# A last pass with a ring of sixteen tiles instead of eight, half of them in SBUF that held mixing weights

## The chip, the cores and the metric

The kernel runs on the 8 cores of one Trainium2 chip, each with its own SBUF, PSUM, five engines (TensorE, ScalarE, VectorE, GpSimd, SyncE) and 16 DMA engines. Image i (of 4) belongs to cores 2i and 2i+1; each of the two writes one half of the output rows. The cores don't talk to each other. The metric is the device time of one execution, in microseconds, set by the slowest core. Before the change it is 2883.62 us, the median of 3 runs (2883.14 to 2885.16).

## What is computed

Two residual layers on x of shape (4, 512, 512, 64): group norm and windowed attention, then group norm and a spectral convolution that keeps 32 x 17 Fourier modes and mixes their 64 channels by a complex 64 x 64 matrix each.

```python
x = x + attention_8x8(_gn(x), modulator, w_qkv, b_qkv, w_proj, b_proj)
# layer 1, on v = _gn(x):
spec = rfftn(v over h, w)                   # norm='forward'
xs   = fftshift(spec)[32 middle rows, 17 columns]
conv = einsum('bimn,mnio->bomn', xs, W_real + 1j * W_imag)
x    = x + irfftn(conv placed back among zeros)
```

## The kernel before

A **strip** is 8 image rows of 512 pixels and 64 channels, laid out as 128 partitions of 2048 floats (ROW), 1 MiB. An image has 64 strips; a core writes 32 of them.

Four passes follow each other, each a block of its own with a barrier of all engines behind it. `pass1` reads the image for the statistics of the first norm. `pass2` does the attention strip by strip, stores the new x (x1) of the core's half to DRAM (the last four strips stay in the ring `xs`), and stores y1, the transform along the width. `pass3` finishes the forward transform, takes the statistics of the second norm, mixes the modes and turns them back. `pass4`, the last pass, makes the inverse transform and adds it to x1.

**pass3.** The mixing weights w_mix are 32 blocks of [128, 17 x 64] floats, moved in 8 **quads** of four blocks (2176 KB). Quads 0 and 1 are loaded into `early_w` during pass2. SP then loads quads 2 to 5 into `late_w`, waits for the forward transform (`h_ps`), loads four x1 tiles into `shared`, which held y1 until then, and loads quads 6 and 7 where quads 0 and 1 were, each once TensorE has consumed that quad (`m_ps` counts the quads, L926). TensorE mixes quad by quad (L983 to L994): 17 x 4 matmuls with a 128 x 64 weight load each for 2 columns. SP's part (L925 to L943):

```python
for g in range(EARLY, HELD):                # quads 2 to 5
    load_weights(g)
sp.wait_ge(h_ps, 1)
for i in range(4):                          # units 1, 3, 5, 7
    sp.dma_start(shared[:, ROW * i:ROW * (i + 1)], x1[order[2 * i + 1]])...
for g in range(HELD, QUADS):                # quads 6 and 7
    sp.wait_ge(m_ps, g - HELD + 1)
    load_weights(g)
```

**pass4.** The 32 output strips, here called units u = 0 to 31 in the order of `output_order`, go in pairs. For every group of 8 strips of one half TensorE first makes **lines** (the inverse transform along the height, L1131), which ScalarE and VectorE copy to the tile `lines`. For a pair TensorE makes 8 banks of output (L1150); VectorE adds each onto the x1 tile in place (L1183, `y_ok` counts the adds), and SP stores the tile. Between the pairs of the first 16 units TensorE makes the lines of the second 16. The tiles form a ring of 8: even units in `xs`, odd ones in `shared` (`output_tile`). SP runs through the units in order (L1108 to L1116): it waits for the adds of u, stores u, waits until the store of u-2 has landed, and reloads that tile with the x1 of unit u+6. Every wait on SP holds back all that stands behind it.

Of the kernel before, what the change touches and what calls it, by code (L numbers as in the profile page):

```python
# [13 lines left out]
C = 64  # L14
W = 512
P = 128
NH = 4
HD = C // NH
PS = 8
N = PS * PS  # L20
M1, M2 = 32, 17
# [5 lines left out]
ROW = PS * 2 * E  # L27
# [4 lines left out]
MQ = 4  # L32
QUADS = M1 // MQ
EARLY = 2
HELD = 6
EVEN = 2 * ((M2 + 1) // 2)
EPS = 1e-5
CORES = 8
# [68 lines left out]
def program(nc, ext, out, H):  # L107
    S = H // PS
    HB = min(P, H)
    HQ = H // HB  # L110
    ctx = ExitStack()
    with ctx:
        def sb(stack, name, shape, dt=F32):
            return stack.enter_context(nc.sbuf_tensor(name, shape, dt))

        def sem(name):
            return ctx.enter_context(nc.semaphore(name))

# [21 lines left out]
        x1_loaded = [sem(f"x1_loaded{i}") for i in range(8)]  # L140
        pass1(nc, ext, stats1, ones, group_avg, shared, k, consts, xt_loaded, S)
        pass2(nc, ext, x1, y1, stats1, sqsum, ones, xs, shared, early_w, k, consts, late_consts, xt_loaded, w_loaded,
              y_loaded, S)
        with ExitStack() as late:
            back = sb(late, "back", [P, C, KW])
            pass3(nc, ext, x1, y1, sqsum, group_avg, shared, early_w, k, late_consts, w_loaded, y_loaded, x1_loaded, back, H)
            pass4(nc, ext, x1, xs, shared, k, x1_loaded, back, out, H)


def image(s, S):  # L150
# [15 lines left out]
    return order  # L166


def output_tile(xs, shared, u):

    i = u // 2 % 4
    if u % 2:
        return shared[:, ROW * i:ROW * (i + 1)].rearrange("p (r q c) -> p r q c", r=PS, c=C)
    return xs[:, i].rearrange("p r i a c -> p r (i a) c")


def pass1(nc, ext, stats1, ones, group_avg, shared, k, consts, xt_loaded, S):

    TB = 4
    PE_PARTS = 3  # L180
# [148 lines left out]
def pass2(nc, ext, x1, y1, stats1, sqsum, ones, xs, shared, early_w, k, consts, late_consts, xt_loaded, w_loaded,  # L329
# [15 lines left out]
    HQ = S * PS // min(P, S * PS)  # L345
    MODE_ROWS = ((0, EVEN), (EVEN, KW - EVEN))
    y1v = y1.rearrange("(s r e) k c -> s r k e c", r=2, e=4)
# [529 lines left out]
            join(pool)  # L877


def pass3(nc, ext, x1, y1, sqsum, group_avg, shared, early_w, k, late_consts, w_loaded, y_loaded, x1_loaded, back, H):  # L880

    HB = min(P, H)
    HQ = H // HB
    NB = 8
    PARTS = [(n, min(n + NB, M2)) for n in range(0, M2, NB)]
    yt = shared[:, 0:HQ * KW * C].rearrange("p (q k c) -> p q k c", q=HQ, c=C)
    with ExitStack() as c:
        sb = lambda n, shape, dt=F32: c.enter_context(nc.sbuf_tensor(n, shape, dt))  # L890
# [6 lines left out]
        late_w = sb("late_w", [P, (HELD - EARLY) * MQ, M2, C])  # L897
# [7 lines left out]
        sem = lambda n: c.enter_context(nc.semaphore(n))  # L905
# [6 lines left out]
        m_ps, m_ok, b_ps = sem("p3_m_ps"), sem("p3_m_ok"), sem("p3_b_ps")  # L912
# [4 lines left out]

        def weights(g):

            at = g % HELD  # L920
            whole, at = (early_w, at) if at < EARLY else (late_w, at - EARLY)
            return whole[:, MQ * at:MQ * (at + 1)]

        @block.sync
        def _(sp):  # L925
            def load_weights(g):  # L926
                sp.dma_start(weights(g).rearrange("p m n o -> p m (n o)"),
                             ext["w_mix"][MQ * g:MQ * (g + 1)].rearrange("m p e -> p m e")).then_inc(w_loaded[g], 16)
# [8 lines left out]
            for i in range(4):  # L937
                sp.dma_start(shared[:, ROW * i:ROW * (i + 1)], x1[order[2 * i + 1]]).then_inc(x1_loaded[4 + i], 16)
            for g in range(HELD, QUADS):

                sp.wait_ge(m_ps, g - HELD + 1)
                load_weights(g)

        @block.tensor
        def _(pe):
# [61 lines left out]
        def _(act):  # L1007
# [62 lines left out]
            dve.wait_ge(back_dve, len(PARTS))  # L1070


def pass4(nc, ext, x1, xs, shared, k, x1_loaded, back, out, H):


    HB = min(P, H)
# [1 line left out]
    PAIRS = 8  # L1078
    CG = 8
    GC = C // CG  # L1080
    TB = 8
    YB = 6
    with ExitStack() as c:  # L1083
        sb = lambda n, shape, dt=F32: c.enter_context(nc.sbuf_tensor(n, shape, dt))
        lines = sb("lines", [P, 2, HB // 2, C])
        ready = sb("p4_ready", [P, 1])
        inv_h, inv_w = k["inv_h"], k["inv_w"]
        bank = lambda n: c.enter_context(nc.psum_tensor(n, [P, 512], F32))
        l_bank = [bank(f"p4_l{i}") for i in range(2)]
        y_bank = [bank(f"p4_y{i}") for i in range(YB)]  # L1090
        sem = lambda n: c.enter_context(nc.semaphore(n))
        stored = [sem(f"p4_stored{i}") for i in range(TB)]
# [5 lines left out]
        order = output_order(H)  # L1098
        COUNT = len(order)

        def slot(u):

            return u // 2 % 4 + 4 * (u % 2)

        @block.sync
        def _(sp):
            flat = lambda u: output_tile(xs, shared, u).rearrange("p r q c -> p (r q c)")
            for u in range(COUNT):  # L1108

                sp.wait_ge(y_ok, 8 * (u // 2) + 7 + u % 2)  # L1110
                sp.dma_start(out[order[u]], flat(u)).then_inc(stored[slot(u)], 16)
# [5 lines left out]
            for t in range(TB):  # L1117
                sp.wait_ge(stored[t], (COUNT // TB) * 16)

        @block.tensor  # L1120
        def _(pe):
# [47 lines left out]
        @block.vector  # L1169
        def _(dve):  # L1170
            for g in range(GC):
                dve.wait_ge(l_ps, g + 1)
                move_lines(nc.vector.tensor_copy, 0, g, 1, l_second)
            for pair in range(PAIRS * BLOCKS):
                for i in range(4):
                    for later in range(2):
                        u, n = 2 * pair + later, 8 * pair + 2 * i + later
                        loads = u // TB + later
                        if i == 0 and loads:
                            dve.wait_ge(x1_loaded[slot(u)], 16 * loads)  # L1180
                        dve.wait_ge(y_ps, n + 1)
                        at = output_tile(xs, shared, u)[:, :, i, :]
# [63 lines left out]
```

## Time and profile before

| | us |
|---|---|
| median of 3 runs | 2883.62 |
| the profiled execution, device time | 2900.72 |
| its span on core 3, the slowest | 2898.9 |
| spans of the 8 cores | 2867.0 to 2898.9 |
| last pass on core 3: first store issued | 2716.70 |

The profile is of one execution, on core 3. Its pages give, per engine, busy time and what it waited for; tables by stage give busy time of each engine, the clock granted to TensorE (1.0 is 2.4 GHz, 0.50 is 1.2 GHz), the share of time in which the core's 16 DMA engines were busy, and what they moved. A row of the order of time names the start, the length, the engine, the line and what was written from what. SPq is SyncE's queue, which issues all DMAs here; the time of such a row is that of the issue, not of the transfer.

### The profile page before, as it was taken

What the parts mean: (1) busy time and instruction counts of PE and PEld (TensorE: products, weight loads), DVE (VectorE), ACT (ScalarE), POOL (GpSimd) and SP (SyncE); (2) the same over time, 40 slices, a digit from 0 to 9 for tenths busy, and PEclk for the clock granted to TensorE, in tenths of its full rate; (3) what the DMA queues carried; (4) which work ended last, traced back from release to release, by engine and by line L of the source; (5) the groups of instructions that cost most, each with busy time, mean ns of one, the idle gap of its engine ahead of it and who ended that gap; (6) DMA issues with size and microseconds to landing.
All of it is one profiled execution on the core that took longest, in us unless ns stands there. A gap on an engine that the chain in (4) does not pass through costs nothing. (4 is left out here: it accounts for less than half of the span.)

```text
span 2898.9 us, 147349 instructions; the slowest of 8 cores (2867.0 to 2898.9 us)
## 1 busy us (share of the span) xinstructions
PE 2764.8 (95%) x64006; PEld 2057.9 (71%) x64006; DVE 2141.3 (74%) x2871; ACT 1969.3 (68%) x5092; POOL 1463.6 (50%) x2052
## 2 busy tenths in 40 slices
PE   8997999999999999999999999999999999988875
PEld 1116787877777877788777777877777877867532
DVE  8985777777778777788777777777777877860443
ACT  5655777777777777777777777777777777760200
POOL 0003555666666666666666666666666666650000
PEclk8888889999999999999999999999999999995655
DMA  9992212111111111111122222222222222117499
GB/s 304 338 321 100 79 64 79 64 64 64 64 64 64 64 64 64 64 64 64 64 78 93 93 93 93 93 93 92 93 93 92 93 92 92 49 52 261 156 329 327
DMA packets 68440, 331.09 MB, mean 114 GB/s; under 512 B 26132, under 2 KB 27028, under 8 KB 31448
## 3 DMA queue, kind: packets, MB, share of 16 engines
q1 hardware_dynamic: 67800, 321.66, 31.9%
q8 instruction: 511, 8.37, 1.2%
q14 instruction: 129, 1.06, 0.1%
HBM read 254.26 MB, written 67.37 MB: 111 GB/s over the span
## 5 line engine op out<-in xcount | busy, mean ns | idle before, releaser
L825 POOL TENSOR_SCALAR k_heads<-k_sb,head_mask 128x256 f32<-128x256 f32 x1024 | 477.0, 478 | 906.8 <-ACT k_sb L685 906.8
L650 ACT ACTIVATE probs<-turn_bank 128x512 f32<-128x512 f32 x1024 | 557.2, 595 | 199.9 <-PE turn_bank L545 187.7
L737 DVE TENSOR_REDUCE peak<-score_banks 128x16 f32<-128x1024 f32 x512 | 622.4, 1216 | 24.9 <-PE score_banks L529 24.1
L741 DVE TENSOR_TENSOR shifted<-score_banks,peak 128x1024 f32<-128x1024 f32 x512 | 626.9, 1224 | 17.5
L529 PEld LDWEIGHTS score_banks<-k_heads,q_sb 32*64 32x64 f32 x16384 | 448.9, 133 | 195.9 <-issue 194.8
L529 PE MATMUL score_banks<-k_heads,q_sb 32*64 32x128 f32 x16384 | 576.6, 276 | 6.0 <-DVE shifted L741 3.2
L676 ACT ACTIVATE v_diag<-yv_bank 64x128 f32<-64x128 f32 x2048 | 554.3, 271 | 26.4 <-PE yv_bank L514 8.4
L545 PE MATMUL turn_bank<-ident,shifted 128*128 128x128 f32 x4096 | 564.9, 281 | 0.0
L545 PEld LDWEIGHTS turn_bank<-ident,shifted 128*128 128x128 f32 x4096 | 442.7, 141 | 89.3 <-issue 89.2
L780 DVE TENSOR_TENSOR xs<-qk_banks,xs 128x256 f32<-128x256 f32 x512 | 217.4, 425 | 314.4 <-ACT k_sb L685 271.8
L859 POOL TENSOR_TENSOR shared<-shared,mod_cur 128x512 f32<-128x512 f32 x256 | 325.4, 1272 | 231.5 <-DVE sum_sq L805 231.5
L685 ACT ACTIVATE k_sb<-qk_banks,b_in 128x256 f32<-128x256 f32 x512 | 243.7, 476 | 289.2 <-DVE q_sb L764 289.2
L840 POOL TENSOR_TENSOR folded<-xs 128x256 f32<-128x256 f32 x512 | 362.2, 728 | 8.5 <-DVE xs L780 8.5
L563 PE MATMUL value_bank<-probs,v_diag 128*32 128x64 f32 x16384 | 339.0, 223 | 6.6 <-issue 5.4
L514 PE MATMUL yv_bank<-w_v,shared 128*128 128x128 f32 x2048 | 316.6, 278 | 13.5 <-POOL shared L859 13.2
L755 DVE TENSOR_TENSOR heads<-value_bank,inv_sum 128x256 f32<-128x256 f32 x512 | 217.5, 425 | 149.7 <-ACT inv_sum L664 149.7
L850 POOL TENSOR_TENSOR sum_sq<-sum_sq,sq 128x512 f32<-128x512 f32 x256 | 327.3, 1278 | 1.1 <-ACT sq L695 1.1
L572 PE MATMUL value_bank<-probs,ones_diag 128*32 128x256 f32 x4096 | 321.2, 382 | 4.3 <-issue 4.3
L498 PE MATMUL qk_banks<-shared,w_qk 64*64 64x128 f32 x8192 | 324.1, 273 | 1.1 <-issue 1.1
L563 PEld LDWEIGHTS value_bank<-probs,v_diag 128*32 128x32 f32 x16384 | 254.9, 110 | 96.6 <-issue 94.9
L514 PEld LDWEIGHTS yv_bank<-w_v,shared 128*128 128x128 f32 x2048 | 272.8, 194 | 14.2 <-issue 14.2
L764 DVE TENSOR_SCALAR q_sb<-qk_banks,b_q 128x256 f32<-128x256 f32 x512 | 243.2, 475 | 21.8 <-PE qk_banks L498 21.8
(120 smaller groups left out, 2572.8 us busy)
## 6 DMA issues: line engine op xcount, KB each, us to landing
p_x<-in_x SPq DMA_DIRECT2D x64, 1024.0 KB, 7.1
shared<-in_x_t SPq DMA_DIRECT2D x64, 1024.0 KB, 5.0
xs<-in_x SPq DMA_DIRECT2D x64, 1024.0 KB, 5.1
x<-xs SPq DMA_DIRECT2D x28, 1024.0 KB, 4.4
shared<-x SPq DMA_DIRECT2D x16, 1024.0 KB, 17.1
out<-xs SPq DMA_DIRECT2D x16, 1024.0 KB, 18.4
out<-shared SPq DMA_DIRECT2D x16, 1024.0 KB, 18.6
xs<-x SPq DMA_DIRECT2D x12, 1024.0 KB, 16.5
```

What stands on the lines that cost most here:

```text
L514: last = nc.tensor.matmul(yv_bank[:, (2 + q) * P:(3 + q) * P], tok, w_v[:], start=True, stop=True)
L529: last = nc.tensor.matmul(score_banks[64 * half:64 * half + 64, o:o + P], q_sb[rows, t % 4, pair % 2, pair // 2, :], k_heads[rows, t % 4, ...
L545: last = nc.tensor.transpose(turn_bank[u][:, o:o + P], shifted[:, t % 2, g, UP * u + j].rearrange("p h n -> p (h n)"), ident[:])
L563: nc.tensor.matmul(value_bank[o:o + 32, pair * N:pair * N + N], v_diag[:, t % NC, 2 * pair + g, ab].rearrange("p h k -> p (h k)"), probs[: ...
L650: nc.scalar.activation(probs[:, t % 2, UP * u:UP * u + UP].rearrange("p a g h n -> p (a g h n)"), turn_bank[u][:], ACT.Exp)\
L676: last = nc.scalar.activation(dst[:, :, odd, :, h, :], src[:, :, h], ACT.Copy)
L737: nc.vector.tensor_reduce(peak[:, t % 2, :], rows, axis=AX.X, op=ALU.max).then_inc(peak_ok, 1)
L741: nc.vector.tensor_tensor(shifted[:, t % 2].rearrange("p g w h n -> p (g w h) n"), rows, peak[:, t % 2, :].unsqueeze(2).to_broadcast([P, C ...
L825: last = nc.gpsimd.tensor_scalar(k_heads[:, c % 4, :, :, h, :].rearrange("p o w n -> p (o w) n"), k_sb[:, c % 2].rearrange("p o w n -> p ( ...
L840: last = nc.gpsimd.tensor_tensor(folded[:, eo, rows].rearrange("p r i c -> p (r i) c"), side(0), side(1), op)
L850: nc.gpsimd.tensor_tensor(sum_sq[:], sum_sq[:], sq[:, g % 2, :], ALU.add).then_inc(sum_ok, 1)
L859: nc.gpsimd.tensor_tensor(part, part, mod_cur[:].unsqueeze(1).to_broadcast([P, WG, N]), ALU.add)\
```

## The change

The ring grows from 8 tiles to 16 (TILES). Units 0 to 7 of each 16 lie as before; units 8 to 11 lie in `early_w`, and 12 to 15 in the second half of `room`, which is the former `late_w`, now allocated for both passes. `lines` is no longer a tile of its own: it lies in the first half of `room`. Mixing's quads 6 and 7 go where quads 2 and 3 were, not 0 and 1. SP therefore waits in pass3 for quads 2 and 3 to be consumed ahead of them, then loads units 8 to 11 and, once quads 4 and 5 are consumed, units 12 to 15. In pass4 a store of u-2 is followed by the load of unit u+14, and only 16 units are reloaded. VectorE waits for a load for every unit but the four of `xs` that pass2 left in place. `stored` and `x1_loaded` have 16 semaphores each.

```diff
+def output_tile(tiles, u):
+    xs, shared, early_w, room = tiles
+    v = u % TILES
+    if v < 8 and v % 2 == 0:
+        return xs[:, v // 2].rearrange("p r i a c -> p r (i a) c")
+    if v < 8:
+        whole, at = shared[:], v // 2
+    elif v < 12:
+        whole, at = early_w[:].rearrange("p m n o -> p (m n o)"), v - 8
+    else:
+        whole, at = room[:, 2 * MQ:].rearrange("p m n o -> p (m n o)"), v - 12
+    return whole[:, ROW * at:ROW * (at + 1)].rearrange("p (r q c) -> p r q c", r=PS, c=C)
...
         def weights(g):
-            at = g % HELD
-            whole, at = (early_w, at) if at < EARLY else (late_w, at - EARLY)
+            at = g if g < HELD else g - HELD + EARLY
+            whole, at = (early_w, at) if at < EARLY else (room, at - EARLY)
...
             for g in range(HELD, QUADS):
-                sp.wait_ge(m_ps, g - HELD + 1)
+                sp.wait_ge(m_ps, g - HELD + EARLY + 1)
                 load_weights(g)
+            for u in range(8, 12):
+                load_x1(u)
+            sp.wait_ge(m_ps, HELD)
+            for u in range(12, 16):
+                load_x1(u)
...
-        lines = sb("lines", [P, 2, HB // 2, C])
-        ready = sb("p4_ready", [P, 1])
+        lines = tiles[3][:, 0:2 * MQ].rearrange("p m n o -> p (m n o)")[:, 0:HB * C].rearrange("p (b h c) -> p b h c", b=2, c=C)
...
-                if v >= 0 and v + TB < COUNT:
-                    sp.wait_ge(stored[slot(v)], (v // TB + 1) * 16)
-                    sp.dma_start(flat(v), x1[order[v + TB]]).then_inc(x1_loaded[slot(v)], 16)
+                if v >= 0 and v + TILES < COUNT:
+                    sp.wait_ge(stored[v % TILES], (v // TILES + 1) * 16)
+                    sp.dma_start(flat(v), x1[order[v + TILES]]).then_inc(x1_loaded[v % TILES], 16)
...
-                        loads = u // TB + later
+                        kept = u % TILES < 8 and not later
+                        loads = u // TILES + (0 if kept else 1)
```

In pass3 SP's queue stood so before (w_mix are the weights, x is x1 in DRAM, `shared<-y` loads y1; the semaphores in brackets are what the instruction waits for):

```order
L931 DMA shared<-y 128x2176
L927 DMA late_w<-in_w_mix 128x4x1088 x4
L938 DMA shared<-x 128x2048 [waits p3_h_ps]
L938 DMA shared<-x 128x2048 x3
L927 DMA early_w<-in_w_mix 128x4x1088 [waits p3_m_ps] x2
```

And stands so now:

```order
L942 DMA shared<-y 128x2176
L938 DMA room<-in_w_mix 128x4x1088 x4
L950 DMA shared<-x 128x2048 [waits p3_h_ps]
L950 DMA shared<-x 128x2048 x3
L938 DMA room<-in_w_mix 128x4x1088 [waits p3_m_ps] x2
L950 DMA early_w<-x 128x2048 x4
L950 DMA room<-x 128x2048 [waits p3_m_ps]
L950 DMA room<-x 128x2048 x3
```

Eight loads of x1 have come behind the last two weight loads, which now wait for a higher count of consumed quads.

The end of SP's queue in pass4 before, from the last reloads on:

```order
L1111 DMA out<-xs 128x2048 [waits p4_y_ok]
L1116 DMA xs<-x 128x2048 [waits p4_stored3]
L1111 DMA out<-shared 128x2048 [waits p4_y_ok]
L1116 DMA shared<-x 128x2048 [waits p4_stored7]
L1111 DMA out<-xs 128x2048 [waits p4_y_ok]
L1111 DMA out<-shared 128x2048 [waits p4_y_ok]
L1111 DMA out<-xs 128x2048 [waits p4_y_ok]
L1111 DMA out<-shared 128x2048 [waits p4_y_ok]
L1111 DMA out<-xs 128x2048 [waits p4_y_ok]
L1111 DMA out<-shared 128x2048 [waits p4_y_ok]
```

And now:

```order
L1126 DMA out<-xs 128x2048 [waits p4_y_ok]
L1131 DMA room<-x 128x2048 [waits p4_stored14]
L1126 DMA out<-shared 128x2048 [waits p4_y_ok]
L1131 DMA room<-x 128x2048 [waits p4_stored15]
L1126 DMA out<-xs 128x2048 [waits p4_y_ok]
L1126 DMA out<-shared 128x2048 [waits p4_y_ok]
L1126 DMA out<-xs 128x2048 [waits p4_y_ok]
L1126 DMA out<-shared 128x2048 [waits p4_y_ok]
L1126 DMA out<-xs 128x2048 [waits p4_y_ok]
L1126 DMA out<-shared 128x2048 [waits p4_y_ok]
L1126 DMA out<-early_w 128x2048 [waits p4_y_ok] x4
L1126 DMA out<-room 128x2048 [waits p4_y_ok] x4
```

The last reload stood ahead of 6 stores and now stands ahead of 14.

## Rows read from the trace of the kernel before

**Rows 1.** Spans and mean granted clock of the cores.

```profile
core 3: 2898.9 us, clock 0.928
```

**Rows 2.** Waits, 2560 to 2899 us: total us, times, longest us.

```profile
DVE shared L1183 <- DMA shared<-x: 63.0, 12, 6.4
...
PE p_y L1150 <- DVE shared L1183: 38.9, 11, 4.8
```

**Rows 3.** Stages: length, busy us by engine, then PEclk, DMA share, GB/s.

```profile
2735.00:2760.00 25.00, 20.67 (x136) 9.75 (x135) 13.22 (x22) 4.24 (x5) 0.00 (x0) 0.64 0.99 337
2760.00:2800.00 40.00, 31.99 (x117) 14.81 (x119) 14.52 (x24) 6.12 (x6) 0.00 (x0) 0.50 0.99 327
2800.00:2850.00 50.00, 32.46 (x65) 16.83 (x63) 19.37 (x32) 0.00 (x0) 0.00 (x0) 0.50 1.00 332
2850.00:2885.00 35.00, 23.57 (x46) 11.55 (x43) 13.07 (x22) 0.00 (x0) 0.00 (x0) 0.50 1.00 348
```

**Rows 4.** DMA issues, 2560 to 2899 us: count, size, median us to landing.

```profile
shared<-x SPq DMA_DIRECT2D x16, 1024.0 KB, 17.1
out<-xs SPq DMA_DIRECT2D x16, 1024.0 KB, 18.4
...
xs<-x SPq DMA_DIRECT2D x12, 1024.0 KB, 16.5
...
early_w<-in_w_mix SPq DMA_DIRECT2D x2, 2176.0 KB, 28.9
```

**Rows 5.** SP's issues in order of time: start us, us, line, what.

```profile
2625.88 11.36 SPq L938 DMA_DIRECT2D shared<-x  x4
2640.02 7.64 SPq L927 DMA_DIRECT2D early_w<-in_w_mix  x2
2716.70 0.36 SPq L1111 DMA_DIRECT2D out<-xs  x1
...
2725.75 0.33 SPq L1111 DMA_DIRECT2D out<-xs  x1
...
2868.25 0.33 SPq L1116 DMA_DIRECT2D shared<-x  x1
```

**Rows 6.** TensorE in order of time: start us, us, line, what.

```profile
2632.56 14.67 PE L991 MATMUL p_mix<-mixed_in,early_w 128*64 128x2 f32 x272 [4.24 <-DVE mixed_in L1062]
...
2676.77 14.75 PE L991 MATMUL p_mix<-mixed_in,early_w 128*64 128x2 f32 x272
...
2717.81 7.20 PE L1150 MATMUL p_y<-lines,inv_w 34*128 34x512 f32 x16
2724.94 1.93 PE L1131 MATMUL p_l<-inv_h,back 128*34 128x64 f32 x32
```

**Rows 7.** Stretches of 5 us in the columns of rows 3.

```profile
2640.00:2645.00 5.00, 5.00 (x98) 5.00 (x98) 0.00 (x0) 0.00 (x0) 0.00 (x0) 0.50 1.00 320
...
2670.00:2675.00 5.00, 4.71 (x90) 4.62 (x90) 0.00 (x0) 0.00 (x0) 0.00 (x0) 0.50 0.74 299
...
2680.00:2685.00 5.00, 5.00 (x100) 5.00 (x98) 0.00 (x0) 0.00 (x0) 0.00 (x0) 0.50 0.00 0
...
2710.00:2715.00 5.00, 4.96 (x16) 2.40 (x16) 3.30 (x6) 0.00 (x0) 0.00 (x0) 0.63 0.02 3
...
2875.00:2880.00 5.00, 5.00 (x13) 2.76 (x11) 2.29 (x4) 0.00 (x0) 0.00 (x0) 0.50 1.01 388
2880.00:2885.00 5.00, 2.46 (x4) 0.66 (x3) 1.56 (x3) 0.00 (x0) 0.00 (x0) 0.50 1.02 372
2885.00:2890.00 5.00, 1.31 (x2) 0.00 (x0) 2.71 (x5) 0.00 (x0) 0.00 (x0) 0.50 0.94 383
```

**Rows 8.** The same columns: core 7, core 0 and core 1, in that order.

```profile
2855.00:2860.00 5.00, 0.00 (x0) 0.00 (x0) 0.00 (x0) 0.00 (x0) 0.00 (x0) 0.50 0.98 333
...
2860.00:2865.00 5.00, 2.76 (x4) 0.50 (x2) 2.30 (x4) 0.00 (x0) 0.00 (x0) 0.50 1.02 424
...
2860.00:2865.00 5.00, 2.04 (x2) 0.49 (x2) 4.16 (x7) 0.00 (x0) 0.00 (x0) 0.50 0.96 398
```

More of the change, by code:

```diff
@@ L35 @@
 HELD = 6
+TILES = 16
 EVEN = 2 * ((M2 + 1) // 2)
@@ L139, in program @@
         y_loaded = [sem(f"y_loaded{i}") for i in range(HQ)]
-        x1_loaded = [sem(f"x1_loaded{i}") for i in range(8)]
+        x1_loaded = [sem(f"x1_loaded{i}") for i in range(TILES)]
         pass1(nc, ext, stats1, ones, group_avg, shared, k, consts, xt_loaded, S)
@@ L145, in program @@
             back = sb(late, "back", [P, C, KW])
-            pass3(nc, ext, x1, y1, sqsum, group_avg, shared, early_w, k, late_consts, w_loaded, y_loaded, x1_loaded, back, H)
-            pass4(nc, ext, x1, xs, shared, k, x1_loaded, back, out, H)
+            room = sb(late, "room", [P, (HELD - EARLY) * MQ, M2, C])
+            tiles = (xs, shared, early_w, room)
+            pass3(nc, ext, x1, y1, sqsum, group_avg, tiles, k, late_consts, w_loaded, y_loaded, x1_loaded, back, H)
+            pass4(nc, ext, x1, tiles, k, x1_loaded, back, out, H)
 def image(s, S):
@@ L166, in output_order @@
     return order
[L169 to L174, printed above, removed]
+def output_tile(tiles, u):
[10 more added lines that the diff above has]
+    return whole[:, ROW * at:ROW * (at + 1)].rearrange("p (r q c) -> p r q c", r=PS, c=C)
 def pass1(nc, ext, stats1, ones, group_avg, shared, k, consts, xt_loaded, S):
@@ L877, in _, with pass3 @@
             join(pool)
-def pass3(nc, ext, x1, y1, sqsum, group_avg, shared, early_w, k, late_consts, w_loaded, y_loaded, x1_loaded, back, H):
+def pass3(nc, ext, x1, y1, sqsum, group_avg, tiles, k, late_consts, w_loaded, y_loaded, x1_loaded, back, H):
     HB = min(P, H)
@@ L887, in pass3 @@
     PARTS = [(n, min(n + NB, M2)) for n in range(0, M2, NB)]
+    xs, shared, early_w, room = tiles
     yt = shared[:, 0:HQ * KW * C].rearrange("p (q k c) -> p q k c", q=HQ, c=C)
@@ L896, in pass3 @@
         mixed_in = sb("mixed_in", [P, M1, M2, 2])
-        late_w = sb("late_w", [P, (HELD - EARLY) * MQ, M2, C])
         mixed = sb("mixed", [P, M2, M1])
@@ L936, in _, with load_x1 @@
             order = output_order(H)
-            for i in range(4):
-                sp.dma_start(shared[:, ROW * i:ROW * (i + 1)], x1[order[2 * i + 1]]).then_inc(x1_loaded[4 + i], 16)
+            def load_x1(u):
+                sp.dma_start(output_tile(tiles, u).rearrange("p r q c -> p (r q c)"), x1[order[u]]).then_inc(x1_loaded[u], 16)
+            for u in range(1, 8, 2):
+                load_x1(u)
             for g in range(HELD, QUADS):
-                sp.wait_ge(m_ps, g - HELD + 1)
+                sp.wait_ge(m_ps, g - HELD + EARLY + 1)
                 load_weights(g)
+            for u in range(8, 12):
+                load_x1(u)
+            sp.wait_ge(m_ps, HELD)
+            for u in range(12, 16):
+                load_x1(u)
         @block.tensor
@@ L1070, in _, with pass4 @@
             dve.wait_ge(back_dve, len(PARTS))
-def pass4(nc, ext, x1, xs, shared, k, x1_loaded, back, out, H):
+def pass4(nc, ext, x1, tiles, k, x1_loaded, back, out, H):
     HB = min(P, H)
@@ L1080, in pass4 @@
     GC = C // CG
-    TB = 8
     YB = 6
@@ L1091, in pass4 @@
         sem = lambda n: c.enter_context(nc.semaphore(n))
-        stored = [sem(f"p4_stored{i}") for i in range(TB)]
+        stored = [sem(f"p4_stored{i}") for i in range(TILES)]
         l_ps, l_first, l_second = sem("p4_l_ps"), sem("p4_l_first"), sem("p4_l_second")
@@ L1099, in pass4 @@
         COUNT = len(order)
-        def slot(u):
-            return u // 2 % 4 + 4 * (u % 2)
         @block.sync
         def _(sp):
-            flat = lambda u: output_tile(xs, shared, u).rearrange("p r q c -> p (r q c)")
+            flat = lambda u: output_tile(tiles, u).rearrange("p r q c -> p (r q c)")
             for u in range(COUNT):
                 sp.wait_ge(y_ok, 8 * (u // 2) + 7 + u % 2)
-                sp.dma_start(out[order[u]], flat(u)).then_inc(stored[slot(u)], 16)
+                sp.dma_start(out[order[u]], flat(u)).then_inc(stored[u % TILES], 16)
                 v = u - 2
-                if v >= 0 and v + TB < COUNT:
-                    sp.wait_ge(stored[slot(v)], (v // TB + 1) * 16)
-                    sp.dma_start(flat(v), x1[order[v + TB]]).then_inc(x1_loaded[slot(v)], 16)
-            for t in range(TB):
-                sp.wait_ge(stored[t], (COUNT // TB) * 16)
+                if v >= 0 and v + TILES < COUNT:
+                    sp.wait_ge(stored[v % TILES], (v // TILES + 1) * 16)
+                    sp.dma_start(flat(v), x1[order[v + TILES]]).then_inc(x1_loaded[v % TILES], 16)
+            for t in range(TILES):
+                sp.wait_ge(stored[t], (COUNT // TILES) * 16)
         @block.tensor
@@ L1177, in _ @@
                         u, n = 2 * pair + later, 8 * pair + 2 * i + later
-                        loads = u // TB + later
+                        kept = u % TILES < 8 and not later
+                        loads = u // TILES + (0 if kept else 1)
                         if i == 0 and loads:
-                            dve.wait_ge(x1_loaded[slot(u)], 16 * loads)
+                            dve.wait_ge(x1_loaded[u % TILES], 16 * loads)
                         dve.wait_ge(y_ps, n + 1)
-                        at = output_tile(xs, shared, u)[:, :, i, :]
+                        at = output_tile(tiles, u)[:, :, i, :]
                         nc.vector.tensor_tensor(at, y_bank[n % YB][:].rearrange("p (r c) -> p r c", c=C), at, ALU.add)\
```

## Prediction

> **What bounds the kernel now.** I began with the span of each core: core 3 ends last, at 2898.9 us [rows 1], so every time below is core 3's unless another is named. The profiled execution took 2900.72 us; the 1.8 us around the span are not touched.
>
> Next the waits of the last 340 us, since the change edits nothing ahead of mixing. VectorE, which adds the second layer onto the x1 tiles in the last pass, waited 63.0 us for reloads into shared, in 12 waits, and TensorE waited 38.9 us for VectorE's adds [rows 2]. So TensorE's pauses are handed on from the DMAs.
>
> Then the busy time by stage. From 2735 to 2885 us the 16 DMA engines are 0.99 to 1.00 busy at 337, 327, 332 and 348 GB/s [rows 3]. Weighted with their 25, 40, 50 and 35 us that is 335 GB/s. TensorE is busy 20.7 of 25 us in the first of these rows and 32.5 of 50 in the third. The last pass is bound by DMA throughput, not by the delay of one store and reload: a store takes 18.4 us to land and a load 16.5 to 17.1 [rows 4], but several overlap and the engines never pause.
>
> What the pass moves: 32 stores, half of them out of xs, and 24 reloads (12 into xs, 12 of the 16 into shared; the other 4 go out during mixing), each 1024 KB [rows 4], which is 1.049 MB. That is 56 tiles.
>
> **What the change takes out of the pass.** With 16 tiles in the ring only units 16 to 31 are reloaded: 16 loads instead of 24, so 48 tiles instead of 56. Eight tiles are 8.39 MB; at 335 GB/s they take **25.0 us**. Nothing else in the pass changes its bytes. The pass starts as before: the first store goes out at 2716.70 and the third, of the next pair, at 2725.75 [rows 5]; from the third on SP issues store, reload, store, reload in the old pattern, and the DMA engines should be full from there in both kernels.
>
> **What it moves into mixing.** Two weight loads (quads 6 and 7) wait for quads 2 and 3 to be consumed, not 0 and 1, and eight x1 loads follow them on SP. Mixing runs from 2632.56, its last two quads from 2676.77 [rows 6]: six quads in 44.2 us, 7.37 us each. So quads 2, 3 and 5 end at about 2654.7, 2662.0 and 2676.8.
> In the kernel before, quad 6's load goes out at 2640.02 [rows 5], and the queue drains inside 2670 to 2675, where the DMA share is 0.74, so at about 2673.7; from then on the engines rest (0.00 and 0.02 busy at 2680 and 2710) [rows 7]. The two weight loads are the last in that queue; at 2176 KB each [rows 4], 2.23 MB, they take 6.65 us apiece, so all ahead of them is done at about 2660.4. The new issue at 2654.7 is still before that: the queue has no gap, quad 6 lands at about 2667 and quad 7 at about 2674. They are wanted at 2676.8 and 2684.1, margins of some 10 us. **Cost of the later weight loads: nothing**; the cover is what still stands in the queue, and without it the price is the lateness itself. Its upper bound is the time to land that the two loads have now, 28.9 us [rows 4], from 2654.7: 2683.6, so 6.8 us late. It can't gain, as mixing never waits for weights now. I take 0, because that 28.9 us was spent behind a fuller queue.
>
> The first four extra loads (into early_w, free after quad 1) go out behind quad 7's at 2662 and more; SP needs 11.36 us for four such issues with a full queue [rows 5]. They follow quad 7's bytes, 2674 to 2686. The other four (into room, free after quad 5) go out from 2676.8 and land by about 2699. The first store is at 2716.70, so the resting stretch of 41 us takes 25.0 us of loads with some 17 us to spare. SP holds nothing else there, and it leaves the stage by about 2688, ahead of TensorE's end of mixing near 2692. **Cost of the eight loads: nothing.** If that cover is gone, each tile that is still on its way at 2716.70 costs 3.1 us.
>
> Could the transfers slow the mixing? With the engines 1.00 busy TensorE issues 98 matmuls in 5 us, with the engines at rest 98 to 100 [rows 7]. The clock granted is 0.50 (1.2 GHz) in both. No cost.
>
> **What is late next in the last pass.** TensorE: a pair takes 7.20 us and the line group behind it 1.9 us at 1.2 GHz [rows 6], so 9.1 for the first eight pairs and 7.2 for the others: the last pair is ready about 7 x 9.1 + 8 x 7.2 = 121 us after the first, at 2838. The DMA queue, full from 2725.75, then still has about 10 of its 46 tiles to move. So TensorE has over 30 us of slack, and DMA stays the bound to the end, at 2725.75 + 46 x 3.13 + the landing.
>
> **Stores without loads.** The old order ends on 6 stores with no reload behind them, the new one on 14, so 8 more tiles move in a stores-only stretch. That price isn't shown alone by the trace; the nearest rows are the old ends of cores. After its last reload (2868.25 [rows 5]) core 3 moves 388, 372 and 383 GB/s [rows 7], so 8.39 MB take 22.0 us instead of 25.0: a gain of 3.0. Core 7, which ends first, while others still load, shows 333 [rows 8]: a gain of 0. Below nothing: the lowest row at full share in the coarse table, 327, costs 0.6 us. I take **2.0 us**, nearer to core 3, since core 3 is what is timed and its neighbours are as near to their own ends as they were.
> Cores 0 and 1 moved 424 and 398 GB/s in one and the same 5 us of stores [rows 8]. The Trainium skill (HBM Reference, Specifications (TRN2)) gives an effective 358 GB/s to each core when both cores of a domain stream; by that figure the stores-only stretch would give 8.39/0.358 = 23.4 us, a gain of 1.6 and not 2.0. These rows are above that figure in the stretch; which cores share a domain no row here shows.
>
> The other edits (16 semaphores instead of 8 to wait for at the end, the lines held in room's first half, two allocations dropped) add no transfer and no engine instruction to the path; I take 0.
>
> **Sum.** 25.0 + 2.0 = 27.0 us out of the profiled execution: 2900.72 - 27.0 = 2873.7. The median of the runs shown is 2883.62, 17 us under the profiled one; the last pass moves the same bytes there, so I take off the same: **2856.6, rounded to 2857 us**.
>
> **Rivals.**
> A. The weights come late after all. For it: each is issued 14.7 us later than now. Against: the margins of 10 us. At its bound of 6.8 us: 2863.4.
> B. The change doesn't hide what it says it hides: the extra loads reach into the last pass, because the queue is slower than counted or SP is held. If the four into room all fall there: 4 x 3.13 = 12.5 us are lost, 2869. If all eight do, 25 us are lost: 2882, no change. Against it: 41 us of rest in [rows 7].
> C. The pass runs faster than counted: 14 stores at the 411 GB/s that is the mean of cores 0 and 1 [rows 8] take 35.7 us, not 43.8, a gain of 8.1 over the bare 25.0: 2850.5, and a little less where the old end had gaps.
> D. Slower: quads 6 and 7 stall the mixing by more than the pass gains. It is one mechanism, the two weight loads' time from issue to landing. TensorE stalls from the point where that exceeds 22 us (2676.8 - 2654.7), and the kernel turns slower by over 0.2% where it exceeds 22 + 27 + 6 = 55 us. At twice the 28.9 us of now, 57.8, the stall is 35.7 us: 2857 + 35.7 = 2892. Against it: nothing in the queue ahead is new.
>
> **How the numbers follow.** Forecast, 2851 to 2863: 0.78. A (to 2864): 0.07. B: 0.06, of which 0.02 end within no change. C beyond the forecast's low end: 0.05. D: 0.02. A gain lost to something not named: 0.02. The measurement can tell about 0.2% (5.8 us) from no change. Faster 0.78 + 0.07 + 0.04 + 0.05 = 0.94, same 0.02 + 0.02 = 0.04, slower 0.02. The range holds the forecast, A and most of C and of B's smaller half: 2848 to 2866.
>
> **What would show it.** In the new profile: DMA busy through 2675 to about 2699 where it rested; no wait of TensorE in mixing; VectorE's 63.0 us wait for reloads nearly gone, and TensorE's for VectorE's adds too; TensorE and VectorE finished some 30 us before the end, the chain ending in plain stores; DMA share still 1.00 from the third store to the end at 335 GB/s or more. It would be wrong if TensorE waited for weights in mixing, if the DMA share in the last pass fell under 0.95, or if the stores-only stretch ran under 300 GB/s.

## The result, and the profile after

The changed kernel took 0.9913 of the time of the kernel before, with a 95% interval of 0.9885 to 0.9942. On the median before of 2883.62 us that is 2858.5 us, 25 us less. Its three undisturbed runs took 2854.44, 2857.96 and 2864.32 us. The forecast was 2857 us with a range of 2848 to 2866.

The profiled run is the one of 2857.96 us. Its slowest core is core 4, and all rows here are core 4's unless another is named.

```profile
core 4: 2856.1 us, clock 0.952
```

For mixing, SP's issues, in the columns of [rows 5], show the later weight loads (room<-in_w_mix) and the eight loads behind them, and then the last pass: its first three stores, the last reload, and the last four stores in a row.

```profile
2637.01 7.73 SPq L938 DMA_DIRECT2D room<-in_w_mix  x2
2644.78 2.49 SPq L950 DMA_DIRECT2D early_w<-x  x4
2658.98 2.15 SPq L950 DMA_DIRECT2D room<-x  x4
...
2698.95 0.34 SPq L1126 DMA_DIRECT2D out<-xs  x1
...
2699.55 0.34 SPq L1126 DMA_DIRECT2D out<-shared  x1
...
2707.99 0.33 SPq L1126 DMA_DIRECT2D out<-xs  x1
...
2802.03 0.33 SPq L1131 DMA_DIRECT2D room<-x  x1
...
2816.58 10.04 SPq L1126 DMA_DIRECT2D out<-room  x4
```

TensorE in order of time answers to [rows 6]. The quads of mixing follow one another with no DMA named as releaser, and the last pass ends in one unpaused stretch and a last pair of matmuls at 2816.52.

```profile
2615.04 14.68 PE L1012 MATMUL p_mix<-mixed_in,early_w 128*64 128x2 f32 x272 [4.24 <-DVE mixed_in L1083]
...
2644.40 29.05 PE L1012 MATMUL p_mix<-mixed_in,room 128*64 128x2 f32 x540
...
2757.00 46.41 PE L1165 MATMUL p_y<-room,inv_w 34*128 34x512 f32 x110 [2.44 <-ACT room L1176]
...
2816.52 2.04 PE L1165 MATMUL p_y<-room,inv_w 34*128 34x512 f32 x2 [2.82 <-DVE room L1199]
```

From the start of mixing to the first store there are 83.9 us (2615.04 to 2698.95); before there were 84.1 (2632.56 to 2716.70, [rows 5, 6]). So the change cost nothing there on these two cores. Short stretches, in the columns of [rows 7], show where the moved loads run, and two holes (0.26 and 0.86) at the start of the pass.

```profile
2650.00:2655.00 5.00, 5.00 (x98) 5.00 (x98) 0.00 (x0) 0.00 (x0) 0.00 (x0) 0.50 1.01 341
...
2675.00:2680.00 5.00, 3.07 (x126) 2.83 (x119) 2.34 (x3) 2.37 (x3) 0.00 (x0) 0.82 0.89 370
2680.00:2685.00 5.00, 3.93 (x83) 3.77 (x82) 2.35 (x3) 2.35 (x3) 0.00 (x0) 0.66 0.04 13
...
2705.00:2710.00 5.00, 5.00 (x40) 2.53 (x38) 2.73 (x5) 0.86 (x1) 0.00 (x0) 0.50 0.26 106
...
2725.00:2730.00 5.00, 5.00 (x42) 3.15 (x42) 2.12 (x4) 2.07 (x2) 0.00 (x0) 0.50 0.86 247
```

The loads are done at about 2680, 19 us ahead of the first store, and the DMA engines still rest in between (0.04). The stages of the pass answer to [rows 3]: three with loads and stores mixed, and one in which stores stand alone once the last reloads have landed (2815.66 by the chain below).

```profile
2710.00:2735.00 25.00, 25.00 (x130) 11.36 (x128) 14.96 (x24) 5.33 (x6) 0.00 (x0) 0.50 0.99 316
2735.00:2760.00 25.00, 22.56 (x176) 12.57 (x174) 17.12 (x28) 8.37 (x8) 0.00 (x0) 0.77 1.00 328
2760.00:2803.00 43.00, 43.00 (x101) 30.79 (x98) 29.73 (x47) 0.00 (x0) 0.00 (x0) 0.50 0.98 330
2803.00:2850.00 47.00, 10.28 (x19) 4.79 (x18) 9.25 (x15) 0.00 (x0) 0.00 (x0) 0.50 1.01 360
```

The DMA engines are still the bound: 0.98 to 1.01 in each of these stages. In the last one TensorE is busy 10.28 of 47 us. The waits of the pass answer to [rows 2].

```profile
DVE room L1199 <- DMA room<-x: 12.1, 4, 5.4
...
PE p_y L1165 <- DVE room L1199: 5.3, 2, 2.8
```

Before, VectorE waited 63.0 us for reloads into shared and another 19.2 for those into xs:

```profile
DVE xs L1183 <- DMA xs<-x: 19.2, 9, 2.6
```

Of these 82.2 us 12.7 are left, 12.1 of them for room and 0.6 for early_w, and TensorE's 38.9 us are 5.3. The chain that ended last (start, us, what) shows where these 12.1 come from: the last reload waits for its store, and VectorE for the reload. That is over at 2820; the last 36 us of the core are stores.

```profile
2783.90 18.11 DMA out<-room
2802.01 0.02 issue
2802.03 13.63 DMA room<-x
2815.66 0.02 issue
2815.68 3.08 DVE room L1199 x5
```

One measure serves all experiments below. In every profile it is, for each core, the time from the issue of its second store to its last instruction, and then the mean of the eight cores; below it is called the time in the pass. For core 4 after, that is 2856.1 - 2699.55 = 156.5 us; for core 3 before, 2898.9 - 2717.30 = 181.6. It leaves out what the stages ahead of the pass happen to take in a run. The column beside it is the same mean, from the issue of the last reload.

| kernel | tiles moved in the pass | second store to end, us | last reload to end, us | time against before, with 95% interval |
|---|---|---|---|---|
| before | 56 | 181.8 | 31.0 | 1 |
| after | 48 | 155.5 | 54.3 | 0.9913 (0.9885 to 0.9942) |
| after_again | 48 | 153.1 | 54.6 | 0.9907 (0.9891 to 0.9922) |
| twelve | 52 | 168.2 | 43.4 | 0.9963 (0.9941 to 0.9985) |
| ring_alone | 56 | 181.9 | 47.0 | 1.0005 (0.9986 to 1.0024) |
| ring18 | 46 | 146.5 | 61.3 | 0.9895 (0.9877 to 0.9913) |
| weights_behind | 48 | 154.9 | 55.0 | 0.9932 (0.9914 to 0.9950) |
| no_reload | 32 | 101.6 | - | 0.9769 (0.9733 to 0.9805) |
| early16 | 48 | 154.1 | 54.3 | 0.9908 (0.9892 to 0.9925) |
| ring18_plain | 46 | 147.4 | 61.2 | 0.9893 (0.9874 to 0.9913) |
| late_fill | 48 | 154.6 | 54.4 | 0.9891 (0.9835 to 0.9948) |
| ring18_now | 46 | 150.4 | 63.2 | 0.9870 (0.9834 to 0.9907) |

The pass lost 26.3 us per core (181.8 - 155.5). The ratios of the last two kernels have wide intervals, and I compare these two by the pass alone.

The cores of one profile fall into two groups by how the pass starts. On cores 1 to 3 of the changed kernel TensorE was granted 1.00 between the first and the third store, and these are 4.8 us apart; on the other five it was granted 0.50, and they are 9 us apart. The first group needs 153.1 us in the pass, the second 156.9. Before, the groups (cores 2, 5 and 7, and the rest) needed 179.5 and 183.1. So the change takes 26.4 us from one and 26.2 from the other, and the 26.3 don't hang on how many cores are in which group.

### The profile page after: what moved, and what is told of

It is laid out like the page before. It is cut to its first block and busy times, and to the rows that moved or that the text cites. A ratio compares the mean times of both kernels' runs of the same rounds, so it can differ in the third digit from the quotient of the medians.

```text
span 2856.1 us, 147353 instructions; the slowest of 8 cores (2834.0 to 2856.1 us)
## 1 busy us (share of the span) xinstructions
PE 2707.3 (95%) x64006; PEld 2040.1 (71%) x64006; DVE 2140.7 (75%) x2871; ACT 1961.7 (69%) x5092; POOL 1463.6 (51%) x2052
## 5 line engine op out<-in xcount | busy, mean ns | idle before, releaser
L748 DVE TENSOR_REDUCE peak<-score_banks 128x16 f32<-128x1024 f32 x512 | 622.6, 1216 | 26.4 <-PE score_banks L540 26.0
L574 PEld LDWEIGHTS value_bank<-probs,v_diag 128*32 128x32 f32 x16384 | 252.7, 109 | 97.4 <-issue 96.2
```

The costliest lines, as they stand in the source:

```text
L574: nc.tensor.matmul(value_bank[o:o + 32, pair * N:pair * N + N], v_diag[:, t % NC, 2 * pair + g, ab].rearrange("p h k -> p (h k)"), probs[: ...
L748: nc.vector.tensor_reduce(peak[:, t % 2, :], rows, axis=AX.X, op=ALU.max).then_inc(peak_ok, 1)
```

## The experiments

The first four ask whether the gain is bytes taken out of the pass. The rival is depth: with a ring of 16 tiles a store and its reload have more time before VectorE needs the tile, and that alone might be the gain. All edits are to the changed kernel.

**after_again** is the changed kernel unedited, beside the next three.

> The changed kernel once more, beside the others of this group. Theory (bytes): the last pass is bound by DMA throughput, so eight tiles fewer in it give 25 us, and the stores that stand alone at its end 1 to 2 more: 26 us less than before, a ratio of 0.991. From the second store to the end a core needed 181.8 us before and 155.5 in the first profile of the changed kernel, on the mean of its cores; the same again here. Rival (depth): the ring's depth is what counts, as a tile's store and its reload follow each other; it gives the same number here and is told apart by the kernels beside it.

Measured: 153.1 us in the pass, ratio 0.9907. So the pass repeats within 2.4 us, and a difference of 2 us between two profiles says little. Part of it is the groups: five cores start early here, three in the first profile.

**twelve** has a ring of 12 tiles: four extra loads in mixing in place of eight, 52 tiles moved. The last two hunks adapt the counts of semaphores, since 32 units don't divide by 12.

```diff
-TILES = 16
+TILES = 12
...
-            sp.wait_ge(m_ps, HELD)
-            for u in range(12, 16):
-                load_x1(u)
...
-                sp.wait_ge(stored[t], (COUNT // TILES) * 16)
+                sp.wait_ge(stored[t], len(range(t, COUNT, TILES)) * 16)
...
-                        kept = u % TILES < 8 and not later
+                        kept = u % TILES < 8 and u % TILES % 2 == 0
```

> Half the dose: a ring of 12, with units 8 to 11 loaded during mixing and 12 to 15 not. The last pass then moves 52 tiles, against 56 before and 48 in the changed kernel. Bytes: four tiles at 3.1 us, and four more stores that stand alone: 13 us less than before, some 2871 us, and 13 more than the changed kernel; from the second store to the end 168 to 169 us. Depth: 12 tiles already take a chain of one store and one reload (18.4 + 16.8 us) off the path, so nearly the whole gain, some 2860 us.

Measured: 168.2 us, 13.6 less than before, half of the change's 26.3. The stages of its core 4 run full, at the same rates as the change's.

```profile
2735.00:2760.00 25.00, 17.59 (x54) 8.51 (x50) 6.47 (x12) 2.04 (x2) 0.00 (x0) 0.50 0.99 327
...
2820.00:2850.00 30.00, 11.89 (x22) 5.32 (x20) 9.24 (x15) 0.00 (x0) 0.00 (x0) 0.50 1.01 354
```

**ring_alone** keeps the ring of 16 but loads no tile more in mixing: units 8 to 15 are loaded in the pass itself, so 56 tiles move as before.

```diff
-            for u in range(8, 12):
-                load_x1(u)
-
-            sp.wait_ge(m_ps, HELD)
-            for u in range(12, 16):
-                load_x1(u)
...
-                v = u - 2
-                if v >= 0 and v + TILES < COUNT:
-
-                    sp.wait_ge(stored[v % TILES], (v // TILES + 1) * 16)
-                    sp.dma_start(flat(v), x1[order[v + TILES]]).then_inc(x1_loaded[v % TILES], 16)
+                w = u + 6
+                if 8 <= w < COUNT:
+                    if w >= TILES:
+                        sp.wait_ge(stored[w % TILES], w // TILES * 16)
+                    sp.dma_start(flat(w), x1[order[w]]).then_inc(x1_loaded[w % TILES], 16)
```

> The ring of 16 without the loads during mixing: units 8 to 15 are loaded inside the last pass, one behind each store, so the pass moves its 56 tiles of before. Bytes: no gain, within 3 us of the kernel before, 2882 to 2887 us, second store to end 179 to 183 us, DMA share 1.00. Depth: the gain of the changed kernel, some 2859 us, since no reload waits for a young store any more.

Measured: 181.9 us and a ratio of 1.0005. The deeper ring without fewer bytes gives nothing, and the depth rival falls. The stages of its core 1 show the DMA engines as full, at the rates of [rows 3].

```profile
2735.00:2760.00 25.00, 23.37 (x108) 10.12 (x104) 11.00 (x17) 4.54 (x5) 0.00 (x0) 0.50 0.99 329
2760.00:2800.00 40.00, 29.94 (x112) 14.05 (x112) 14.90 (x24) 4.10 (x4) 0.00 (x0) 0.50 1.00 328
2800.00:2840.00 40.00, 26.11 (x49) 13.05 (x50) 15.91 (x26) 0.00 (x0) 0.00 (x0) 0.50 1.00 333
```

**ring18** goes on in the change's direction: two more tiles in a buffer of their own, loaded in the rest ahead of the first store, so 46 tiles move. It also reloads the first two tiles early, as in early16 below.

```diff
-TILES = 16
+TILES = 18
...
-    xs, shared, early_w, room = tiles
+    xs, shared, early_w, room = tiles[:4]
...
+    if v >= 16:
+        return tiles[4][:, ROW * (v - 16):ROW * (v - 15)].rearrange("p (r q c) -> p r q c", r=PS, c=C)
...
+        extra = sb("extra", [P, 2 * ROW])
+        tiles = tiles + (extra,)
...
+            for u in range(16, TILES):
+                sp.dma_start(flat(u), x1[order[u]]).then_inc(x1_loaded[u], 16)
...
-                v = u - 2
-                if v >= 0 and v + TILES < COUNT:
+                for v in (0, 1) if u == 1 else (u - 2,) if u > 3 else ():
+                  if v + TILES < COUNT:
```

> Further the same way: a ring of 18, two tiles more in SBUF that mixing leaves free, loaded at the very start of the last pass, where the DMA engines rest until the first store; and the first two tiles are reloaded as soon as their stores have landed, not behind the next pair's adds. Bytes: two tiles at 3.1 us are 6.3 us, and the hole behind the first two stores (share 0.26 in 5 us) closes, some 3 us: 9 us less than the changed kernel, near 2850 us, a ratio to before of 0.988. TensorE, which needs some 121 us from the first store to the last pair, isn't yet the bound at 146 us. Depth: no gain over the changed kernel.

Measured: 146.5 us, 6.6 less than after_again and 9.0 less than after. Two tiles alone were expected to give 6.3, tiles and hole together 9, so these two profiles of the changed kernel don't settle whether the hole was worth anything; early16 and ring18_plain below take the two edits apart.

The next three take the steps of the sum apart: the weights' margin, the slack of TensorE, and the hole at the start of the pass.

**weights_behind** puts four extra loads ahead of the two late weight loads.

```diff
+            sp.wait_ge(m_ps, EARLY)
+            for u in range(8, 12):
+                load_x1(u)
             for g in range(HELD, QUADS):

                 sp.wait_ge(m_ps, g - HELD + EARLY + 1)
                 load_weights(g)
-            for u in range(8, 12):
-                load_x1(u)
```

> The cover of the weight loads taken away: units 8 to 11 go out ahead of quads 6 and 7, as soon as quad 1 is consumed, so four tiles (12.5 us) stand between them and the queue's end. Counted from the traces of the changed kernel: y, four quads and four tiles are 14.2 MB, drained some 44 us after the y load; then four tiles, 12.5 us, then quad 6, 6.65 us: it lands some 2 to 4 us after TensorE has consumed quad 5, and quad 7 about when it is wanted. Theory (queue): one wait of TensorE in mixing of 2 to 4 us, the kernel 2 to 4 us slower than the changed one. Rival (weights have more slack, or land in another order): no wait, no difference. Rival (starved behind other loads): a wait of 13 us or more.

Measured: mixing waited for weights on every core, 1.28, 5.20, 0.95, 4.92, 1.46, 3.27, 3.83 and 2.52 us, 2.9 in the mean; in the change none waited. TensorE of core 1 shows it ahead of the last two quads (272 matmuls).

```profile
2649.44 14.51 PE L1013 MATMUL p_mix<-mixed_in,room 128*64 128x2 f32 x267
2669.15 14.68 PE L1013 MATMUL p_mix<-mixed_in,room 128*64 128x2 f32 x272 [5.20 <-DMA room<-in_w_mix]
```

Four tiles take some 12.3 us at the 341 GB/s of mixing (4 x 1.049 MB), and 2.9 of these are seen: by this estimate the margin is about 9.4 us, where I had counted 10 (7 to 11 from core to core). The trace of the change has it directly: on core 4 the two late weight loads, issued at 2637.01 and 2644.35, landed 14.0 and 13.1 us later, some 8 and 9 us ahead of TensorE's need for them (at 7.37 us a quad from 2615.04). The ratio, 0.9932, is higher than the change's, though the intervals overlap.

**no_reload** takes the sixteen reloads out of the pass, which leaves 32 stores; the second half of the output is then not the one wanted.

```diff
-                v = u - 2
-                if v >= 0 and v + TILES < COUNT:
-
-                    sp.wait_ge(stored[v % TILES], (v // TILES + 1) * 16)
-                    sp.dma_start(flat(v), x1[order[v + TILES]]).then_inc(x1_loaded[v % TILES], 16)
...
-                        if i == 0 and loads:
+                        if i == 0 and u < TILES and loads:
                             dve.wait_ge(x1_loaded[u % TILES], 16 * loads)
+                        if i == 0 and u >= TILES:
+                            dve.wait_ge(stored[u % TILES], 16)
```

> What comes next once the reloads are gone: units 16 to 31 are not loaded again, their adds go onto what the first 16 stores have left in the tiles (this leaves out the sixteen reloads, so the values of the second half are not those wanted); VectorE waits for a tile's store instead. Bytes alone: 32 tiles at 3.1 us, 100 us from the second store to the end. TensorE as the next bound, as worked out from its pairs at 1.2 GHz: the last pair 121 us after the first store, and its two stores some 8 us: 128 us from the second store to the end, 26 less than the changed kernel, near 2830 us, with holes in the DMA share. If TensorE is granted 2.4 GHz there, as in two pairs of the changed kernel: nearer to 100.

Measured: 101.6 us. TensorE has become the bound. The stages of the slowest core, 5, show TensorE busy without a pause and the DMA engines at 0.57 and 0.79, but for 20 us in which they are full and move 382 GB/s.

```profile
2710.00:2730.00 20.00, 20.00 (x144) 10.05 (x142) 13.77 (x23) 5.82 (x6) 0.00 (x0) 0.66 0.57 224
2730.00:2750.00 20.00, 17.56 (x188) 9.70 (x185) 18.71 (x32) 8.89 (x9) 0.00 (x0) 1.00 1.01 382
2750.00:2800.00 50.00, 50.00 (x120) 37.36 (x121) 37.21 (x58) 0.00 (x0) 0.00 (x0) 0.51 0.79 320
```

TensorE in order of time on the same core tells why this is not more: a pair is 7.20 us at first, 3.83 in the 20 us with a granted clock of 1.00 (2.4 GHz), and in the unpaused end 54.36 us for eight pairs, 6.8 each.

```profile
2714.62 7.20 PE L1160 MATMUL p_y<-room,inv_w 34*128 34x512 f32 x16
...
2732.96 3.83 PE L1160 MATMUL p_y<-room,inv_w 34*128 34x512 f32 x16
2736.72 1.09 PE L1141 MATMUL p_l<-inv_h,back 128*34 128x64 f32 x32
...
2749.82 54.36 PE L1160 MATMUL p_y<-room,inv_w 34*128 34x512 f32 x128 [2.44 <-ACT room L1171]
```

The cores differ. On cores 0 to 2 all eight pairs that have lines behind them ran at 2.4 GHz, and the pass took 95.5 to 97.4 us; on the other five it took 103.1 to 106.4. On cores 0 and 1 the DMA engines were busy 0.98 or more as well until some 10 to 16 us from the end, so there the two bounds nearly meet.

**early16** fills the first hole: the first two tiles are reloaded right behind the first two stores and not behind the second pair's.

```diff
-                v = u - 2
-                if v >= 0 and v + TILES < COUNT:
+                for v in (0, 1) if u == 1 else (u - 2,) if u > 3 else ():
+                  if v + TILES < COUNT:
```

> One of the two edits of the ring of 18 alone: 16 tiles as in the changed kernel, the first two tiles reloaded as soon as their stores have landed. If the hole behind the first two stores is worth what its idle share says, 3 us less than the changed kernel. If reloads that start there only move slowly, as the first cores of the ring of 18 suggest (share 1.00 at 170 GB/s), no difference.

Measured: 154.1 us, between the two runs of the change. The first 25 us of its core 1 are full (1.00) where after_again's core 1 had 0.88. The rate rose only from 296 to 315 GB/s, because at full share it sometimes fell, as to 206 and 220. First the stretch of after_again, then those of early16.

```profile
2695.00:2720.00 25.00, 25.00 (x130) 11.59 (x126) 13.87 (x23) 6.17 (x6) 0.00 (x0) 0.50 0.88 296
```

```profile
2700.00:2725.00 25.00, 25.00 (x247) 13.58 (x246) 25.00 (x43) 11.31 (x11) 0.00 (x0) 1.00 1.00 315
...
2717.50:2720.00 2.50, 2.50 (x16) 1.37 (x13) 2.50 (x5) 2.12 (x2) 0.00 (x0) 1.00 1.07 220
2720.00:2722.50 2.50, 2.50 (x40) 1.48 (x39) 2.50 (x6) 0.11 (x1) 0.00 (x0) 1.00 0.99 206
```

So a full share is not a rate. The change has such stretches too (290 GB/s at 1.01 on core 4, 2710 to 2715). Why the rate falls there stays open.

**ring18_plain** is ring18 with the change's own order of reloads: its diff is ring18's, as shown, without the last hunk.

> The other edit alone: a ring of 18 with two tiles loaded at the start of the last pass, reloads in the order of the changed kernel. Bytes: two tiles at 3.1 us and two more stores that stand alone: 6 to 7 us less than the changed kernel, 146 to 149 us from the second store to the end. If the two edits need each other, less than 4.

Measured: 147.4 us, 5.7 under after_again and 8.1 under after, around the 6 to 7 expected for two tiles. Mixed, its core 4 runs at the change's rate; in its longer end of stores it moves 374 GB/s in the mean, which is 362 (2805 to 2825), 356 (to 2835) and 419 (to 2845).

```profile
2720.00:2795.00 75.00, 72.59 (x336) 39.97 (x334) 45.85 (x72) 12.35 (x12) 0.00 (x0) 0.52 1.00 332
...
2800.00:2845.00 45.00, 28.29 (x67) 19.93 (x63) 22.20 (x35) 0.00 (x0) 0.00 (x0) 0.50 1.01 374
```

With ring18 it has the shortest pass that computes the whole output. Over the whole run both are under the kernel before by about 1.1%, but their intervals overlap the change's, so that they beat the change is shown in the pass alone.

**late_fill** moves four of the eight extra loads from behind the fifth quad to the start of the pass's own block, after mixing.

```diff
-            sp.wait_ge(m_ps, HELD)
-            for u in range(12, 16):
-                load_x1(u)
...
+            for u in range(12, TILES):
+                sp.dma_start(flat(u), x1[order[u]]).then_inc(x1_loaded[u], 16)
```

> Units 12 to 15 are not loaded during mixing but at the very start of the last pass, some 19 us ahead of its first store. If the rest of the DMA engines between the end of mixing and the first store hides four tiles too (12.5 us), no difference from the changed kernel within 2 us, and 153 to 156 us from the second store to the end. If only mixing hides them: up to 12 us slower, 165 us from the second store to the end.

Measured: 154.6 us, no difference. Its core 2 issues them at 2680.34 and the first store at 2703.06; the two 10 us stretches between show the loads run and end in the rest.

```profile
2680.00:2690.00 10.00, 5.35 (x156) 4.96 (x158) 3.86 (x4) 3.86 (x4) 0.00 (x0) 0.91 0.72 256
2690.00:2700.00 10.00, 8.64 (x118) 7.08 (x115) 6.22 (x8) 4.16 (x4) 0.00 (x0) 0.67 0.40 168
```

So there is room for four tiles even behind mixing; that they ran during mixing is not what the gain hangs on.

**ring18_now** is ring18_plain with the reloads of a pair right behind its own two stores, so that SP waits for those to land before anything else is issued.

```diff
-                v = u - 2
-                if v >= 0 and v + TILES < COUNT:
+                for v in (u - 1, u) if u % 2 else ():
+                  if v + TILES < COUNT:
```

> The ring of 18 with every reload moved up: behind each pair's two stores SP waits for them to land and reloads both tiles, ahead of the next pair's stores. If the early holes in the DMA share (0.2 to 0.6 behind the first two stores) cost their idle share: 3 us less than the ring of 18 in the changed kernel's order, 143 to 145 us from the second store to the end. If SP's waits now leave the queue too short, the DMA share of the pass falls under 0.95 and it is slower than that ring, 150 us or more. If what moves is set by the bytes alone, 147 us as before.

Measured: 150.4 us, 3.0 more than ring18_plain with the same bytes. On its core 4 the DMA engines are no longer full; in the same stretch all eight cores have 0.87 to 0.94, where ring18_plain has 0.99 to 1.00.

```profile
2720.00:2780.00 60.00, 56.33 (x223) 31.81 (x219) 42.20 (x68) 6.31 (x6) 0.00 (x0) 0.60 0.91 281
```

So the order with two more stores between a store and its reload is what keeps the share at 1.00. The 3.0 us are little more than two profiles of one kernel differ by, and the time of the whole run doesn't show them.

## Why the prediction came out as it did, point by point

- **DMA throughput bounds the pass, and eight tiles fewer are worth 25.0 us.** Shown. The pass shrank by 26.3 us against 27.0 in the sum; twelve, with half the tiles, gave 13.6; ring_alone, with none, gave -0.1; ring18_plain, with two more, 5.7 to 8.1 on top. Per tile, 26.3 to 28.7 for eight (after, after_again) and 13.6 for four are 3.3 to 3.6 us, where the sum had 27.0 / 8 = 3.4. On the cores that start early alone, it is 12.0 us for four tiles, 26.4 and 26.8 for eight and 33.0 for ten, 3.0 to 3.4 a tile.
- **17 us less, as the runs are shorter than the profiled execution.** It held. Core 3's extra time lay ahead of the pass: its first store went out at 2716.70, in the mean of the cores at 2698.2, and in the pass it took 181.6 where the mean is 181.8.
- **Stores without loads: 2.0 us gained.** About right. From the last reload to the end there are 23.3 us more (54.3 - 31.0) for eight more tiles, 360 GB/s, so 25.0 - 23.3 = 1.7. The Trainium skill's 358 GB/s per core with both cores of a domain streaming (HBM Reference, Specifications (TRN2)) gave an estimate of 1.6, and this mean over the cores agrees. So do stretches in which every core stores: in after_again, 2815 to 2830, the eight moved 351 to 357. The higher means of single cores come where another core has stopped or is short of work: ring18_plain's core 4 reached 419 when core 5 was down to a share of 0.27, and while no_reload's core 5 moved 382, core 4 moved 331 at 0.88 (times from each core's own start).
- **The two weight loads cost nothing, margin some 10 us.** Shown: no wait in the change, and a margin of 8 to 9 us, read from the change and estimated from weights_behind. Rival A was never near. Of rival D, the time to land was 13.1 to 14.0 us on core 4, far from the 57.8 at which it was priced; a time that long was not tried.
- **Eight loads hidden with some 17 us to spare.** Shown: 19 us from their end to the first store, and late_fill finds room for four of them behind mixing. Rival B falls.
- **Rival C**, stores at 411 GB/s: measured 360. It falls as a mean; 5 us at over 400 GB/s occur, as on core 4 of the change (410, 2810 to 2815).
- **TensorE's last pair 121 us after the first store.** This step was mis-sized. In no_reload it was 89 to 100 us from core to core (core 5: first store at 2704.54, last p_y done at 2804.18). I had put all pairs at the 7.20 us and lines at the 1.9 us of 1.2 GHz. On core 5 five pairs then ran at 2.4 GHz, 3.83 and 1.09 us, and an unpaused pair at 1.2 GHz takes 6.8, not 7.2. The sum didn't hang on it, since the slack was larger than I said, and in the change TensorE ended 37 us ahead of the end where I had said some 30.
- **The DMA engines full from the third store on.** This step failed in part. Ahead of the third store the share was 0.26, and behind it there was another hole of 0.86, since SP issues in order and waits for the next pair's adds. The first hole isn't free: it stands on the cores whose second pair comes 9 us after the first, and these need 3.8 us more than the others. But early16 shows that reloads put into it gain nothing that can be told apart.
- **VectorE's wait for reloads nearly gone.** A miss in size: 12.7 of 82.2 us are left, nearly all at the last reloads into room, and 5.3 of TensorE's 38.9. The prediction had counted only the 63.0 into shared. It cost nothing, as 36 us of stores stood behind it.
- **The rate of 335 GB/s or more to the end.** The mixed stages ran at 316, 328 and 330, a little under; only with the 360 of the stores is the mean 337 (weights of 25, 25, 43 and 47 us). The 335 of the sum was such a mean too: its last row, 348, holds the old end of stores. At the 328 that the cores before moved while loads and stores were mixed (mean of all eight, 2740 to 2840), eight tiles are 25.5 us and not 25.0.

## What to carry to other kernels

Where a pass moves tiles out and in and the DMA engines are full, count the bytes between its first and its last transfer: here each tile that was loaded in an earlier rest took 3.0 to 3.6 us off, and a deeper ring with the same bytes took off nothing. Look for that rest first (41 us ahead of the first store, with room for ten more tiles in the end), and keep a few transfers in the queue between a store and the reload of its tile. What such a step is worth ends where the next engine takes over, and a run with the transfers left out shows that point: here TensorE, at 101.6 us in the mean of the cores.

## What was not expected of the hardware

- Loads and stores mixed moved 327 to 337 GB/s per core at a DMA share of 0.98 to 1.00 in the stages shown from 2735 us on (before, twelve and ring_alone among them). Stores alone moved some 354 while all cores stored (after_again), 8% over the 328 of the mixed mean of all cores before.
- A core that still stores when the other of its pair (0 and 1, 2 and 3, and so on) has stopped goes faster. In ring18 core 1 moved 342 GB/s in the first of these stretches and 7 in the second (times from each core's own start); core 0 moved:

```profile
2815.00:2820.00 5.00, 0.00 (x0) 0.00 (x0) 0.00 (x0) 0.00 (x0) 0.00 (x0) 0.50 1.01 356
2825.00:2830.00 5.00, 0.00 (x0) 0.00 (x0) 0.00 (x0) 0.00 (x0) 0.00 (x0) 0.50 1.01 424
```

  Over all profiles but no_reload's, the steps of 4 us at full share near the end of each core average 422 GB/s where the other core of the pair has stopped and 356 where it hasn't. So a rate read from the end of the core that ends last can be too high for the rest.
- At a full share the rate can be far lower for some microseconds: 206 and 220 GB/s in early16. No run here settles why.
- TensorE's granted clock was 1.00 for 20 us of no_reload. Ahead of them it had been busy 20.00 of 20 us, at a mean of 0.66. In them it was busy 17.56 of 20 us, and behind them, busy 50.00 of 50 us, it had 0.51. In the change it was 0.77 in one stage and 0.50 in the others. Which it gets set TensorE's own time, and at the start of the pass it shows in the pass too: in the eight profiles that have both groups of cores (before, after, after_again, twelve, ring_alone, weights_behind, ring18_plain, late_fill) those granted 0.50 there needed 1.0 to 5.2 us more than those granted 0.81 to 1.00.
